# A perceiver kernel: fewer clearing matmuls at the start, idle matmuls moved behind a branch

**Profiler page.** The page is one execution under the profiler, slowest core; times in us unless marked ns, Lnnn a source line. Parts: engine busy times, 40 slices in busy tenths (PEclk is TensorE's granted clock), DMA queues, the critical chain, the costliest instruction groups (busy, mean ns, idle before and its releaser), DMA issues.

```text
span 347.0 us, 14530 instructions
## 1 busy us (share of the span) xinstructions
PE 328.4 (95%) x6273; PEld 262.2 (76%) x6273; DVE 89.5 (26%) x164; ACT 249.4 (72%) x313; POOL 63.6 (18%) x72
## 2 busy tenths in 40 slices
PE   8699999999999999999999999999999998649896
PEld 3578888888888888888888888888888886345343
DVE  4622121212121212222221212121212120424431
ACT  3488888888888888888888888888888878001120
POOL 6212121212121221212121212121212110010000
PEclk9999999999999999999999999999999999759999
DMA  6439434347463364543734545427334320399000
GB/s 230 152 118 297 149 94 138 109 110 250 119 239 108 121 227 125 193 159 98 253 95 140 213 145 206 142 91 257 99 110 127 96 93 4 125 413 419 21 2 17
DMA packets 32722, 52.94 MB, mean 153 GB/s; under 512 B 3888, under 2 KB 23600, under 8 KB 30640
## 3 DMA queue, kind: packets, MB, share of 16 engines
q1 hardware_dynamic: 32544, 52.33, 45.2%
q10 hardware_dynamic: 144, 0.13, 0.1%
HBM read 33.05 MB, written 0.13 MB: 96 GB/s over the span
## 4 chain that ended last, share of the span: by engine, by line
PE 89%; DVE 3%; issue 2%; DMA 2%; ACT 1%; POOL 1%; SPq 1%; DVEq 0%; ACTq 0%
PE o_ps L459 26%; PE k_ps L407 20%; PE v_ps L423 18%; PE s_ps L444 15%; PE s_ps L1125 2%; DMA ctx_f<-in_ctx_t 2%; ACT weights_f L582 1%; PE k_ps L1144 1%; PE v_ps L1144 1%; PE s_ps L1048 1%; PE k_ps L735 1%; PE s_ps L1071 1%; PE o_ps L780 0%; PE o_ps L1048 0%; POOL ctx_lo L374 0%
## 5 line engine op out<-in xcount | busy, mean ns | idle before, releaser
L582 ACT ACTIVATE weights_f<-s_ps 128x1024 f32<-128x1024 f32 x196 | 189.7, 1021 | 40.1 <-PE s_ps L444 40.1
L374 POOL TENSOR_TENSOR ctx_lo<-ctx_f,ctx_hi 128x512 f16<-128x512 f32 x49 | 57.0, 1162 | 216.3 <-ACT ctx_hi L558 216.3
L459 PE MATMUL o_ps<-weights_f,v_st 128*17 128x128 f32 x3136 | 95.2, 273 | 0.0
L619 DVE SCALAR_TENSOR_TENSOR k_lo<-k_ps,k_hi 128x512 f16<-128x512 f32 x49 | 33.9, 691 | 205.5 <-ACT k_hi L564 205.5
L459 PEld LDWEIGHTS o_ps<-weights_f,v_st 128*17 128x17 f32 x3136 | 81.3, 97 | 5.2
L444 PE MATMUL s_ps<-q_st,kst 64*128 64x128 f16 x1568 | 61.4, 217 | 2.3 <-ACT weights_f L582 1.8
L444 PEld LDWEIGHTS s_ps<-q_st,kst 64*128 64x128 f16 x1568 | 44.0, 94 | 23.4 <-issue 17.4
L407 PE MATMUL k_ps<-ctx_hi,wk_hi 128*128 128x256 f16 x196 | 37.9, 275 | 0.6 <-POOL ctx_lo L374 0.4
L423 PE MATMUL v_ps<-wv_hi,ctx_hi 128*128 128x256 f16 x196 | 37.4, 273 | 0.0
L407 PE MATMUL k_ps<-ctx_hi,wk_lo 128*128 128x256 f16 x196 | 37.4, 273 | 0.0
L423 PE MATMUL v_ps<-wv_hi,ctx_lo 128*128 128x256 f16 x196 | 37.4, 273 | 0.0
(11 more groups left out here) (142 smaller groups left out, 122.5 us busy)
## 6 DMA issues: line engine op xcount, KB each, us to landing
m_sb<-in_m SPq DMA_DIRECT2D x16, 1024.0 KB, 5.7
ctx_f<-in_ctx_t SPq DMA_DIRECT2D x49, 256.0 KB, 2.8
kst<-k_hi SPq DMA_DIRECT2D x98, 128.0 KB, 2.1
kst<-k_lo SPq DMA_DIRECT2D x48, 128.0 KB, 2.1
wq_sb<-in_wq SPq DMA_DIRECT2D x1, 768.0 KB, 7.3
w_sb<-in_w SPq DMA_DIRECT2D x1, 768.0 KB, 6.3
m_sb<-in_wk SPq DMA_DIRECT2D x1, 256.0 KB, 2.7
m_sb<-in_wv SPq DMA_DIRECT2D x1, 256.0 KB, 7.3
```

The costliest lines, as they stand in the source:

```text
L374: nc.gpsimd.tensor_tensor(ctx_lo[b][:, :, :], ctx_f[c.parity(k)][:, :, :], ctx_hi[b][:, :, :], ALU.subtract).then_inc(s("ctx_lo"), 1)
L459: mm = nc.tensor.matmul(o_ps[half][PR * j:PR * j + VC, col:col + T], v_st[b][:, t, half * HH + h, :], weights_of(c, i)[:, w:w + T], start= ...
L582: nc.scalar.activation(weights_of(c, i)[:, :], s_ps[i % 2][:, :], ACT.Exp).then_inc(s("weights"), 1)
L619: nc.vector.scalar_tensor_tensor(out=k_lo[b][:, :, :], in0=k_ps3, scalar=1.0 / GROWN, in1=k_hi[b][:, :, :], op0=ALU.mult, op1=ALU.subtract ...
```

**Timings so far.**

- median of 3 runs: 349.06 us (348.89 to 349.36)
- profiled execution, its own time: 349.06 us
- its span: 347.0 us
- TensorE matmul busy: 328.4 us (95%)
- ScalarE / VectorE / GpSimd busy: 249.4 / 89.5 / 63.6 us
- first scores of the stream begin: 18.08 us
- last weighted values end: 296.3 us
- weight loads of the two idle matmuls before the branch: 301.57 and 302.00 us

**Task.**

```python
# x: 128 x 256 queries, ctx: 12544 x 256, 16 heads of 16
x = x + softmax(q(layernorm(x)) @ k(ctx).T / 4) @ v(ctx) @ Wo.T + bo      # cross-attention
x = x + (tril(q @ k.T) @ v) @ W2 + b2      # of layernorm(x), no softmax
x = x + gate * expert(layernorm(x))        # top-1 of 8 experts, 16 places each, relu, 256 -> 1024 -> 256
```

**Patch.** Four things. The clearing matmuls at the start become 8 instead of 16, wait for all of GpSimd's small memsets and not for `zeros` alone, and the two more that stood between the transposes of xn and the query projection go. The copy of the third query slot moves from ScalarE to GpSimd. VectorE makes `ident_q` after `xn_t` instead of before the first `k_lo`. Two idle matmuls before the branch become ten behind it.

```diff
--- before.py
+++ after.py
@@ -226,7 +226,7 @@
         gen = Sems(nc, ctx, "gen")
         gmax = Sems(nc, ctx, "gmax")
         ROW_DMAS = 9
-        CLEARED = 4 + RING
+        CLEARED = 5 + RING
         NDMA = NSLOT
 
         class Chunk:
@@ -279,7 +279,7 @@
             def fills(self, k):
                 return self.j + 1
 
-        WARM = 8
+        WARM = 4
         HEAD, TAIL = 9, 8
         assert (NCH - HEAD - TAIL) // RING == E
         assert (NCH - HEAD - TAIL) % RING == 0 and HEAD % RING == 1
@@ -387,6 +387,9 @@
             if first:
                 pool_rstd(pool, pro)
             pool_ctx_lo(pool, s, c, 1)
+            if first:
+                pool.wait_ge(pro("q_hi"), 1)
+                nc.gpsimd.tensor_copy(q_rep[:, :, :, 2], q_rep[:, :, :, 0]).then_inc(pro("q_rep"), 1)
             pool_ctx_lo(pool, s, c, 2)
 
             def body(c):
@@ -488,7 +491,6 @@
 
             pe.wait_ge(pro("consts"), 16)
             pe_turn(pe, pro, xn, pro("xn"))
-            pe_clear([0, 1])
             pe.wait_ge(pro("xn_t"), 1)
             pe.wait_ge(pro("wq"), 16)
             for e in range(KT):
@@ -496,19 +498,13 @@
                 mm = nc.tensor.matmul(q_ps, xn_t[:, e, :], w, start=(e == 0), stop=(e == KT - 1))
             mm.then_inc(pro("q_ps"), 1)
 
-        def pe_clear(halves):
-
-            for half in halves:
+        def pe_pass(pe, s, first):
+
+
+            for half in [0, 1] * (WARM if first else 1):
                 nc.tensor.matmul(o_ps[half][:, :], zeros[:, 0:P], zeros[:, :], start=True, stop=False,
                                  skip_group_check=True)
-
-        def pe_pass(pe, s, first):
-
-
-            pe_clear([0, 1] * (WARM if first else 1))
             c = Chunk(0)
-            if first:
-                pe.wait_ge(pro("cleared"), CLEARED)
             for m in range(KT):
                 if first:
                     pe.wait_ge(pro("wk_lo"), m + 1)
@@ -596,8 +592,6 @@
             if first:
                 act.wait_ge(pro("q_ps"), 1)
                 nc.scalar.activation(q_rep[:, :, :, 0], q_ps, ACT.Copy).then_inc(pro("q_hi"), 1)
-                act.wait_ge(pro("q_hi"), 1)
-                nc.scalar.activation(q_rep[:, :, :, 2], q_rep[:, :, :, 0], ACT.Copy).then_inc(pro("q_rep"), 1)
             act_ctx_hi(act, s, c, 2)
             act_keys(act, s, c, 1)
             if first:
@@ -673,11 +667,10 @@
                 dve_moments(dve, pro, x_sb)
                 dve_key_weights(dve)
                 dve_normed(dve, pro, x_sb)
-                dve.wait_ge(pro("consts"), 16)
+            dve_keys(dve, s, c, 0)
+            if first:
+                dve_turned(dve, pro, SCALE)
                 nc.vector.tensor_copy(ident_q[:, :], ident).then_inc(pro("ident_q"), 1)
-            dve_keys(dve, s, c, 0)
-            if first:
-                dve_turned(dve, pro, SCALE)
                 dve.wait_ge(pro("wv"), 16)
                 nc.vector.tensor_scalar(wv_hi[:, :, :], wv_f, GROWN, None, ALU.mult).then_inc(pro("wv_hi"), 1)
                 dve.wait_ge(pro("q_hi"), 1)
@@ -805,7 +798,7 @@
 
         @block.gpsimd
         def _(pool):
-            nc.gpsimd.memset(zeros[:, :], 0.0).then_inc(pro("zeros"), 1)
+            nc.gpsimd.memset(zeros[:, :], 0.0).then_inc(pro("cleared"), 1)
             nc.gpsimd.memset(ones[:, :], 1.0).then_inc(pro("cleared"), 1)
             nc.gpsimd.memset(ones_row[:, :], 1.0).then_inc(pro("cleared"), 1)
             nc.gpsimd.memset(minus_half[:, :], -0.5).then_inc(pro("cleared"), 1)
@@ -1011,7 +1004,7 @@
 
         @block.tensor
         def _(pe):
-            pe.wait_ge(pro("zeros"), 1)
+            pe.wait_ge(pro("cleared"), CLEARED)
             pe_pass(pe, fast, True)
 
             pe_attended(pe, 1)
@@ -1035,8 +1028,8 @@
                 pe_attended(pe, 2)
                 pe_wo(pe, 2)
             pe_wo(pe, 1)
-            pe_idle(2)
             if_overflowed(pe, general)
+            pe_idle(10)
 
 
             pe_turn(pe, ln1, xn, ln1("xn"))
```

More of the change, by code:

```diff
@@ L675, in dve_pass @@
                 dve_normed(dve, pro, x_sb)
-                dve.wait_ge(pro("consts"), 16)
-                nc.vector.tensor_copy(ident_q[:, :], ident).then_inc(pro("ident_q"), 1)
             dve_keys(dve, s, c, 0)
@@ L680, in dve_pass @@
                 dve_turned(dve, pro, SCALE)
+                nc.vector.tensor_copy(ident_q[:, :], ident).then_inc(pro("ident_q"), 1)
                 dve.wait_ge(pro("wv"), 16)
```

**Estimate beforehand.** The prediction took the middle stream as bound by TensorE and untouched, so only the two ends counted: 349.06 + 1.5 (end) + 0.2 (start) = 350.8 us. The range was 349.4 to 352.4 us.

**Outcome.** New time over old: 1.0079, so slower.

The changed kernel took 351.53 us (median of 20 runs, 349.12 to 355.23), the kernel before 348.94 us beside it (20 runs, 347.89 to 353.75). The ratio is 1.0079, with an interval of [1.0053, 1.0105]: about 2.75 us slower.

A forecast was written before the change was run, and what follows sets the result against it.

The forecast's parts named there:

- The ten idle matmuls' own time: Behind the branch at the kernel's end: ten idle matmuls need 4.3 to 5.3 us, putting the transposes about 3.4 us late.
- Passing the branch earlier: At the kernel's end: the branch is reached without the two idle matmuls ahead of it, saving about 0.9 us.
- What the higher clock gives back: At the kernel's end: warmed transposes of xn and projections run faster, returning at most 2.2 us, likelier 1.9.
- The start: Fewer, later clearing matmuls cost 0.2 us in the mean; the second chunk's input at 10.24 us ends this stage.
- The copies: At the start: the copy on GpSimd and the later ident_q end before the second keys do, costing 0.
- The end's term: The kernel's end, from the branch through the projections, comes out 1.5 us longer.

The follow-up runs named there:

- the kernel with two clears: The kernel before with only TensorE's part of the start changed, and 2 clearing matmuls instead of 8; ratio 1.0029 [0.9989, 1.0069] against the kernel before.

**Why the prediction was right in direction and missed at the start.**

The forecast was 350.8 us, in a range from 349.4 to 352.4, made of 1.5 us more at the end of the kernel and 0.2 at its start. The kernel became 0.79% slower, 351.53 us by the median, for two reasons that were run apart. With only the idle matmuls moved (ten behind the branch for two ahead of it) the kernel measured 1.0061 [1.0036, 1.0086] of before, about 2.1 us: **this is the larger part by these means, and its cause is that the ten run for 4.0 to 4.5 us, nearly all of it at the low clock (granted clock 0.50), directly in front of the transposes of xn, on the path that sets the end**. With only TensorE's start changed it measured 1.0030 [1.0005, 1.0055], about 1.05 us, because eight clearing matmuls do not reliably bring the clock up before the first keys. (The two intervals overlap, so which part is larger is not shown beyond doubt.) With only the copy and `ident_q` moved it measured 0.9985 [0.9965, 1.0005]. The sum of the three, about 2.6 us, agrees with the 2.75 us of the whole change. In the one profiled execution of the changed kernel the split is the other way round, 1.73 us at the start and 1.20 at the tail, since in that execution the rise was missed.

**The ten idle matmuls' own time: right in kind, at the low edge in size.** It was forecast at 4.3 to 5.3 us, from the 1.06 us that two took. They took 4.45 us with the idle matmuls moved alone, but 4.01 us in the changed kernel's chain and 3.89 us with sixteen clears put back into it, since there the clock rose before the last of them ended (near 312.2 us in the changed kernel, whose transposes start at 312.56). They could not hide in the wait: xn was ready at 306.28 us (0.73 us from 305.55) in the changed kernel, and TensorE passed the branch only at 308.71. Counted from the transposes of the attended rows, which stand ahead of all this, the transposes of xn start 3.21 us later than before in the changed kernel (12.01 against 8.80) and 3.61 later with the idle matmuls moved alone (12.41); about 3.4 was forecast.

**Passing the branch earlier: a little too large.** The two matmuls ahead of the branch were credited with 0.9 us. Counted from the transposes of the attended rows, TensorE came past the branch after 8.80, 9.20, 8.32 and 8.21 us in four executions with the two ahead of it (8.21 in the kernel with two clears), and after 8.16, 8.17, 8.23 and 8.46 us in four without: 0.4 us between the means, with ranges that overlap. The prediction read the wait as the branch's because the profile shows no releaser ("issue", 4.60 us before and 5.38 after); without any idle matmuls there it is 5.37 us, so it is not their doing. Nor does the passing follow the end of TensorE's own work: the output projection ahead of it took 1.10 us with the idle matmuls moved alone and 2.05 with none, and the branch was passed after 8.17 and 8.46 us.

The Trainium skill, in "Runtime: NRT & Kernel Launch", section "Instruction fetch mechanics", says that a taken branch to a page not at hand forces a fetch by DMA before the engine goes on. The trace agrees that TensorE stands still behind the branch, for 5.38 us, with the DMA engines busy at a share of 1.0; that it waits for this fetch, no run here shows. The rivals, the reading of the flag and the large weight load that fills the DMA engines, were not taken away either, so the cause of the wait stays open.

**What the higher clock gives back: right.** Forecast 1.9 us, at most 2.2. The transposes fell from 0.69 to 0.38 us and the projections from 3.76 to 2.05 us, together 2.0; with the idle matmuls moved alone the transposes fell only to 0.61 us, and 1.8 came back. So the end of the kernel came out 3.21 - 2.0 = 1.2 us longer in the profiled execution (1.5 forecast), and 3.61 - 1.8 = 1.8 us with the idle matmuls moved alone. With all idle matmuls at the branch taken out, the ratio was 0.9966 [0.9930, 1.0002]: against 1.0061 with the ten, which says that the ten cost more than they return, by 2.0 us in the two traces (29.71 against 27.70 us from the transposes of the attended rows to the experts), and that the two ahead of the branch were worth nothing that can be measured.

**The start: the step that failed.** The prediction gave it 0.2 us, because the second chunk's input, which lands at 10.24 us, was to set the end of the stage even if the rise to full speed was missed. In the changed kernel it did not. In the kernel before, TensorE waited for the low half of that chunk (`ctx_lo`):

```profile
10.84 1.13 PE L496 MATMUL s_ps<-wq_sb,xn_t 128*128 128x256 f32 x4 [0.32 <-DVE xn_t L764]
...
12.40 0.39 PE L407 MATMUL k_ps<-ctx_hi,wk_hi 128*128 128x256 f16 x2 [0.43 <-POOL ctx_lo L374]
```

In the changed kernel it was ready before TensorE was:

```profile
10.76 1.15 POOL L374 TENSOR_TENSOR ctx_lo<-ctx_f,ctx_hi 128x512 f16<-128x512 f32 x1 [3.73 <-ACT ctx_hi L554]
...
11.27 2.07 PE L498 MATMUL s_ps<-wq_sb,xn_t 128*128 128x256 f32 x4 [1.31 <-DVE xn_t L757]
```

The low half was there at 11.91 us (10.76 + 1.15), yet TensorE was in the query projection until 13.34, since that took 2.07 us instead of 1.13 and began 0.43 us late (`xn_t` stands behind the first `k_lo` on VectorE, which waits for the slow first keys). Then the second chunk's keys took 2.27 us instead of 1.48. So the lateness is 0.94 us when those keys begin (13.34 against 12.40) and 1.73 when they end, and the first scores begin 1.73 us late. The prediction priced the low clock for the first keys only, most of which waiting indeed hides, and left out the two groups behind them. With the sixteen clears put back into the changed kernel the first scores began at 18.23 us instead of 19.81, and its ratio was 1.0063 [1.0039, 1.0087], the same as with the idle matmuls moved alone. With TensorE's start changed alone, the clock had risen in the execution profiled, and three of the twelve runs were at 348 us as before; six lay at 350.4 us in the mean, 1.8 above the 348.6 of the kernel before, which is close to the 1.73 us that a missed rise cost in the trace.

The time from the first key matmul to the first scores leaves out when the loads land. It was 13.03 us in the changed kernel and 13.05 with two clears, where the keys ran at the low clock. It was 10.33 to 10.41 us in five executions with the keys at full speed, four of them with sixteen clears and one with eight, whether the pair between the transposes and the query projection was there or not. Only in the kernel before was it 11.00, as TensorE waited there for the transposes' constants and for the second chunk. So a missed rise costs 2.6 us where the data is at hand, and 1.7 against the one execution that had to wait for it.

That eight clears sometimes suffice is shown by two executions: both sent them at 2.34 us, one had them in 3.22 us with the keys at 0.39 us a pair, the other in 3.60 us with the keys at 0.61. With sixteen, sent at 1.31 us, the rise came at different points too, as they took 5.18, 5.56, 6.03 and 6.05 us in four executions; but the keys behind them ran at full speed in each. The Trainium skill says in "TensorE: Matmul & The Clock Gate", section "Part 1: The HAM clock gate", that the point of the rise differs from run to run of one kernel; these traces agree, with 3.22 and 3.60 us for the same eight and 5.18 to 6.05 us for the same sixteen. The share of executions that miss it was not counted: only one execution of each kernel was profiled, and the groups are read from the times.

**The copies: right in size, not in reason.** Moving the query slot's copy to GpSimd and making `ident_q` later was forecast at 0, because both would end before the second chunk's keys do. With these two moved alone GpSimd's copy ended after those keys, at 13.70 us against 13.41, and TensorE waited 0.35 us for it. It costs nothing because ScalarE's copy is waited for as long, 0.34 us with the idle matmuls moved alone.

The range held the time. By the ratio the change cost about 2.75 us where the sum had 1.7. The start's term is the one that was mis-sized: 0.2 us forecast, 1.05 measured alone, 1.73 in the changed kernel's trace, and its 0.2 rested on a wrong account of what ends that stage. The end's term, 1.5 forecast, measured 2.1 alone by the ratio and 1.2 to 1.8 in the traces; its interval, about 0.9 us to either side, holds the forecast.

**What to carry to other kernels.**

Idle matmuls are free only in a wait that is still open when they are issued: compare the time at which the engine reaches them with the time at which their successor's input is ready, and count them at the low clock. Matmuls that warm the engine at the start need a margin: sixteen had brought the clock up before the first keys in all five executions profiled, eight in one of two. A number that works in one execution can miss in the next, so look at the spread of the runs and not at one trace. And when a stage is expected to end with a load, check the low clock against every group up to the stage's end, as the group behind the load can become the last.

**What the runs showed that was not expected.**

The granted clock in the windows does not show the low clock at the very start. The window after the first keys began in the changed kernel (first line; the two others are of its timeline) reads

```profile
7.00:8.60 1.60, 1.60 (x9) 1.00 0.99 369
...
7.19 0.63 PE L410 MATMUL k_ps<-ctx_lo,wk_hi 128*128 128x256 f16 x2
7.61 0.63 PE L410 MATMUL k_ps<-ctx_hi,wk_lo 128*128 128x256 f16 x2
```

with 1.00 granted, while pairs of key matmuls start 0.42 us apart (6.78, 7.19, 7.61 in its timeline), against 0.22 apart at full speed (6.79, 7.02, 7.24 with TensorE's start changed alone). Near a kernel's start the spacing of the matmuls is the measure.

The start also moves by about 1.5 us with the loads: the first scores began at 17.20, 18.08, 18.10, 18.08, 18.23 and 18.74 us in six executions with the keys at full speed, and x arrived at 4.84, 5.72, 6.34, 6.40, 6.55 and 6.99 us in them. A difference of that size between two traces is not yet an effect of a change.
